# Scales of 4-bit codes: one transfer with a repeated source in place of eight

### What is the reference?

```python
x = L0_attn_u
...
x = x + gb * _L0_ffn_ref(h, L0_ffn_gate_w, L0_ffn_wg, L0_ffn_wu, L0_ffn_wd)     # experts
...
x = x + ga * _L1_attn_ref(h, ...)                                               # attention
h = _layernorm(x, axis=-1) * (1 + cb) + sb
x = x + gb * _L1_ffn_ref(h, L1_ffn_gate_W_packed, L1_ffn_gate_scales, ...)      # 4-bit MLP

def dequant_nvfp4(W_packed, scales, block=32):
    low = W_packed & 15
    high = W_packed >> 4 & 15
    idx = jnp.stack([low, high], axis=-1).reshape(N, -1)
    vals = NVFP4_LUT[idx]
    vals = vals.reshape(N, K // block, block) * scales[:, :, None]
```

### What does the change do?

The eight lines of scales of a gate or up chunk are read by one transfer whose source has a repeated dimension: eight lines, each read 16 times, onto 128 partitions. For a down chunk there are two such transfers, one for each half of the chunk's columns. The counts that VectorE waits for follow the number of transfers.

```diff
-        DEC_LOADS = [144 * len(range(n % 2, n + 1, 2)) for n in range(NQ)]
+        DEC_LOADS = [sum(32 if m < 8 else 48 for m in range(n % 2, n + 1, 2)) for n in range(NQ)]
...
                     sp.dma_start(pk[i].bitcast(i32), src[:, c * QC:(c + 1) * QC]).then_inc(pk_loaded[i], 16)
-                    for r in range(8):
-                        sp.dma_start(sc[i][16 * r:16 * r + 16, :], scales[r:r + 1, c * QC:(c + 1) * QC].to_broadcast([16, QC])).then_inc(pk_loaded[i], 16)
+                    sp.dma_start(sc[i], scales[:, c * QC:(c + 1) * QC].unsqueeze(1).to_broadcast([8, 16, QC])).then_inc(pk_loaded[i], 16)
                 else:
...
                     blocks = dsc.rearrange("(a r) b -> r a b", r=8)
-                    for r in range(8):
-                        sp.dma_start(sc[i][16 * r:16 * r + 16, :].rearrange("p (a b) -> p a b", b=DM),
-                                     blocks[r:r + 1, 2 * c:2 * c + 2, :].to_broadcast([16, 2, DM])).then_inc(pk_loaded[i], 16)
+                    for a in range(2):
+                        sp.dma_start(sc[i][:, a * DM:(a + 1) * DM], blocks[:, 2 * c + a, :].unsqueeze(1).to_broadcast([8, 16, DM]))\
+                            .then_inc(pk_loaded[i], 16)
```

### What does the profiler show before the change?

One profiled execution on the slowest core, in us unless ns is written; L12 is line 12 of the kernel. 1 busy time (PEld: TensorE's weight loads), 2 busy tenths in 40 slices (PEclk: granted clock), 3 DMA queues, 4 the chain that ended last, 5 costly groups with the idle time before them and its releaser, 6 DMA issues.

```text
span 669.9 us, 10108 instructions
## 1 busy us (share of the span) xinstructions
PE 585.9 (87%) x3395; PEld 454.9 (68%) x3408; DVE 467.2 (70%) x999; ACT 316.7 (47%) x967; POOL 164.8 (25%) x228
## 2 busy tenths in 40 slices
PE   2899799978997999594669999999998899989995
PEld 0554466667886888382557777778776788878884
DVE  5847768777999998536886898798555557653444
ACT  1764366642322333203599999999975311111110
POOL 1124801020100010167744214000004356400000
PEclk9899899998998999686779999999999999999999
DMA  8200150300365999933335145000000000000000
GB/s 304 104 1 0 36 162 16 106 1 2 116 187 151 289 287 288 343 90 96 93 62 60 29 41 64 1 1 0 1 1 1 0 1 1 1 31 2 1 1 31
DMA packets 23362, 50.33 MB, mean 75 GB/s; under 512 B 5520, under 2 KB 8720, under 8 KB 22800
## 3 DMA queue, kind: packets, MB, share of 16 engines
q1 hardware_dynamic: 18960, 37.10, 17.9%
q0 software_dynamic: 4352, 12.59, 9.2%
HBM read 44.43 MB, written 5.24 MB: 74 GB/s over the span
## 4 chain that ended last, share of the span: by engine, by line
PE 56%; DVE 20%; ACT 14%; issue 5%; DMA 4%; SPq 1%; ACTq 0%; DVEq 0%
PE bank L1869 13%; PE bank L1845 7%; ACT arena L738 4%; PE bank L1320 3%; DVE spot L1055 3%; PE bank L1499 3%; PE bank L1515 3%; PE bank L1578 2%; PE bank L1688 2%; PE bank L1743 2%; PE bank L1464 2%; DMA arena<-in_w 2%; ACT arena L520 2%; ACT arena L709 1%; PE bank L1629 1%
## 5 line engine op out<-in xcount | busy, mean ns | idle before, releaser
L844 ACT ACTIVATE arena<-bank 128x512 f32<-128x512 f32 x32 | 19.2, 599 | 115.8 <-PE bank L1869 115.8
L1291 DVE TENSOR_TENSOR arena<-arena,bank 128x512 f32<-128x512 f32 x32 | 22.0, 687 | 60.4 <-ACT arena L844 60.4
L1515 PE MATMUL bank<-spot,h_hi 128*128 128x256 f32 x224 | 56.5, 292 | 5.8 <-DVE spot L1055 5.7
L446 POOL TENSOR_TENSOR low<-arena,gu_hi 128x128 fp32r<-128x128 f32 x56 | 26.0, 495 | 124.1 <-DVE dn_hi L1240 124.1
L1515 PE MATMUL bank<-spot,h 128*128 128x256 f32 x224 | 54.9, 285 | 0.0
L1515 PEld LDWEIGHTS bank<-spot,h_hi 128*128 128x128 f32 x224 | 43.2, 193 | 11.5 <-DVE spot L1055 11.1
L1869 PE MATMUL bank<-h_hi,low 128*128 128x512 f32 x128 | 50.4, 393 | 0.0
L1869 PE MATMUL bank<-h_hi,gu_hi 128*128 128x512 f32 x112 | 44.7, 399 | 1.8 <-issue 0.9
L1869 PE MATMUL bank<-h_low,gu_hi 128*128 128x512 f32 x112 | 44.4, 396 | 0.0
L429 POOL DMA_INDIRECT arena<-expert_out,arena x32 | 32.7, 1022 | 46.0 <-DVE arena L1147 23.1
L575 ACT ACTIVATE arena<-bank,arena 128x256 f32<-128x256 f32 x32 | 16.3, 560 | 58.5 <-PE bank L1515 55.2
(11 more groups left out here) (322 smaller groups left out, 1662.2 us busy)
## 6 DMA issues: line engine op xcount, KB each, us to landing
arena<-in_wgu SPq DMA_DIRECT2D x32, 384.0 KB, 4.2
arena<-in_wd SPq DMA_DIRECT2D x32, 192.0 KB, 5.2
expert_out<-arena POOLq DMA_DIRECT2D x16, 256.0 KB, 5.4
arena<-in_w SPq DMA_DIRECT2D x1, 2048.0 KB, 10.1
arena<-in_wmod SPq DMA_DIRECT2D x1, 1536.0 KB, 14.6
arena<-in_w_in SPq DMA_DIRECT2D x1, 1288.0 KB, 8.5
arena<-in_x SPq DMA_DIRECT2D x1, 1024.0 KB, 5.4
arena<-in_wmod SPq DMA_DIRECT2D x1, 1024.0 KB, 11.5
```

Of the source, the lines that this page charges most:

```text
L446: pool.tensor_tensor(rounded(w[:, j, cols]), w[:, j, cols], rounded(gu_hi[i][:, a, j]), ALU.subtract)
L844: act.activation(gl[n % 3], bank[2 * (n % 3)][:, :], ACT.Gelu_apprx_tanh).then_inc(gl_ready, 1)
L1291: link(dve.tensor_tensor(it[n % 3], gl[n % 3], bank[2 * (n % 3) + 1][:, :], ALU.mult))
L1515: ins = pe.matmul(bank[g % 2][:, 2 * P * j:2 * P * (j + 1)], rounded(part[:, j * P:(j + 1) * P]), rounded(spot[g % 2][:, t, :]), start=t = ...
```

### How long did it take before?

| What | Value |
|---|---|
| Time, median of 3 runs (lowest to highest) | 673.79 us (672.9 to 674.56) |
| Span of the profiled execution | 669.9 us |
| PE, DVE, ACT, POOL busy, share of the span | 87%, 70%, 47%, 25% |
| DVE waiting for scales (down; up), whole stretch from 180 to 345 us | 1.6 us; 0.5 us |
| PE waiting for expert down weights | 3.8 us in two waits, and 1.8 us of weight loads (same waits) |
| 245 to 255 us: PE, DVE busy of 10 us; transfer share; GB/s | 10.00, 9.79; 1.03; 284 |
| 255 to 265 us | 10.00, 9.29; 1.06; 273 |
| 265 to 275 us | 6.23, 5.01; 1.09; 311 |
| 275 to 285 us | 6.25, 4.63; 1.00; 364 |
| Granted TensorE clock, 265 to 275, 275 to 285, 285 to 295 us | 0.85, 0.50, 0.80 |

### What happened to the run time?

The kernel needs nearly the same time, 0.43% more.

| | before | after |
|---|---|---|
| Median of 20 runs each (lowest to highest), us | 672.52 (670.41 to 676.64) | 675.63 (674.09 to 678.44) |
| Ratio, 95% interval | | 1.0043 (1.0028 to 1.0058) |
| Span of the profiled execution, us | 669.9 | 674.7 |

The change makes the kernel slower by 0.43%, some 3 us.

A forecast was written before the change was run, and what follows sets the result against it. VectorE and TensorE, each over 9 of 10 us busy, hide most of the gain; the stage's end lies on the path. 2.1 us at the gate plus 0.4 of VectorE's waits: 673.8 - 2.5 = 671.3 us, range 668.8 to 674.0.

The forecast's parts named there:

- the sum: Expert stage: 2.1 us at the gate, perhaps 0.4 us of VectorE's waits, nothing for earlier expert waits; 673.8 - 2.5 = 671.3 us.
- The rival: Scale loads on half the transfer engines: 256 KB takes 8.2 us or more, not 4.1; about 680 us; slower chance 0.10.
- The gain at SyncE: Expert stage: fewer scale issues on SyncE let later loads go out sooner, 2.5 us in all.
- a sooner issue of the next layer's weights: Stage's end: the issue at 270.21, gated by matmuls ending near 268.05, can move 2.1 us at most.
- 0.4 of VectorE's waits: While the experts run: perhaps 0.4 us won of VectorE's waits for scales, about 2 us in all.
- six fewer issues: SyncE, per chunk: two issues in place of eight, about 0.46 us each, give back 2.8 us per down chunk.

The follow-up runs named there:

- the form 8 x 2: The kernel before with each of the eight scale transfers of gate and up chunks reading its line as 8 x 2 repeats instead of 16; 678.51 us, ratio 1.0080.

### Why was the prediction wrong?

The forecast was 671.3 us (668.8 to 674.0), faster; measured were 675.63 us, slower than before by 3.1 us.

- **The step that failed: the sum has no term for transfers that land later.** The forecast reasoned that only the issues change, since bytes and line lengths stay, and added up what sooner issues give. Bytes and line lengths did stay (50.33 MB; only packets under 512 B became fewer). What changed is the outer count of the source, its slowest dimension: 8 lines in the new transfer, 16 in each one of before. In the changed kernel VectorE waits 5.4 us for scales instead of 2.1, the chunks follow each other every 7.1 us instead of 6.6, and the next layer's weights land 17.8 us after their issue instead of 14.0. The main cause of the loss is this outer count of 8: with it made 16 (each line laid out twice in memory) and the single transfer kept, the kernel took 670.89 us, 0.9971 of before, and the waits for scales were 0.2 us, the period 6.5 us and the landing of the next layer's weights 14.7 us; with 4 outer lines in each of two transfers it took 684.45 us, 1.0167 of before; with 8 and no repeated address 676.94 us, 1.0076 of before.
- **That the outer count acts through the number of DMA engines** is a reading: no view here says which engine moved a packet. The number of packets under 512 B fits one for each outer line of each scale transfer: 16 in the kernel before, 8 in the changed one. The Trainium skill, on the page "DMA: Bandwidth & Descriptors", section "Why a DMA increments its semaphore by 16 and not by 1", says that a transfer runs on the largest number of engines up to 16 that divides the slowest dimension of both its sides, and that, for transfers issued from SyncE, only the engines so used post a completion increment. The packet counts for outer counts of 16, 8 and 4 agree with it in every run.
- **Why the load matters, as an estimate from rows.** Per group of experts the profile's transfers are 1152 KB of expert weights, 256 KB of codes, 256 KB of stores and 256 KB of scales. Spread over 16 engines that is 120 KB each; with the scales on eight, these carry 104 + 32 = 136 KB. At the 298 GB/s of the stretch from 235 to 245 us of before (18.6 GB/s for each engine) 120 KB take 6.6 us and 136 KB 7.5 us. The periods measured were 6.6 us before and 7.1 us after. This gives the direction and not the size. The 298 GB/s are what the stage moved in its periods, so the 6.6 us are no test. At the 364 GB/s moved from 275 to 285 us the 136 KB would take 6.1 us, and nothing would be lost. And at 298 GB/s the 168 KB that four engines would carry with 4 outer lines take 9.2 us, where 7.9 were measured. How near their limit the engines were before (shares of 0.98 to 1.06) isn't shown.
- **The rival was named, with a chance of 0.10 and too large a time.** That a source of eight repeated lines is spread over half the transfer engines, so that scales come late by 1.5 us for each of four down chunks, was forecast to give 680 us. This is the mechanism that fits the runs. Its size was off: the down chunks' waits came to 3.1 us and not 6, the up chunks added 2.3 us that weren't foreseen, and 675.6 us resulted. The chance was the worse error: the shape of the new source stands in the diff, and the transfer engines' share of about 1 in this stretch was read before.
- **The gain at SyncE has its mechanism right, but its size is known only roughly, and not from this kernel.** The forecast was 2.5 us: 2.1 for a sooner issue of the next layer's weights, held back only until group 13 is multiplied, and 0.4 of VectorE's waits. Before, that issue came 2.16 us behind these matmuls; in the changed kernel it comes 0.04 us behind them, but the matmuls are late. One term was sized wrong: six fewer issues were to free 2.8 us per down chunk at 0.46 us each, and about 2.4 came free, as each of the two left takes 0.63 us. In the kernel with 16 outer lines the issue comes 0.05 us behind the matmuls, at 268.72 instead of 270.21 us; the fold of these weights, which waits for their landing, starts only 0.8 us sooner (283.86 against 284.62), as the landing takes 0.8 us longer. VectorE's waits for scales fall by 1.9 us there. The median is 1.9 us under that of before in the same comparison (670.89 against 672.82), and the interval of the ratio allows 0.3 to 3.6 us.
- **Where the loss ends up.** The profiled execution of the changed kernel is 0.9 us behind before any chunk is loaded. With that taken off, the fold of the next layer's weights starts 4.5 us later (289.99 against 284.62): 0.7 us from the later issue of the transfer it waits for (272.18 against 270.62), 3.8 us from its landing. The second tile of rows is combined only 2.3 us later (315.17 against 312.00), since VectorE waited 3.5 us for gathered rows there before and waits 1.7 us now: that wait hides 1.8 of the 2.2 us that are gone.

### What carries over to other kernels?

Before merging small transfers into one, look at the outer dimension of both sides: eight short transfers with 16 outer lines each were faster here (672.5 us) than one with 8 outer lines (675.6 us), and one with 16 outer lines was the fastest (670.9 us, against 672.8 for the eight in the same comparison). The page's line of packets gives a cheap test: in every run here the count under 512 B fits as many small packets for each scale transfer as its outer count. Where the DMA share was near 1, the transfers with 8 outer lines went with later landings of weights that nobody touched (9.3 us, against 6.8 with 16 outer lines and the same issues); with eight transfers of 8 outer lines each and a share of 0.70, these weights landed after 4.6 us.

### What else the runs showed

The form of a source has its price at the issue: one scale transfer of before holds SyncE 0.42 us in most issues (0.46 with the gap to the next), one of 8 lines read 16 times 0.63 us, one of 16 lines read 8 times 0.55 us in gate and up chunks, one of 4 lines read 16 times 0.56 us. It isn't the repeats, as 8 lines of 16 copies in memory, with nothing read twice, take 0.63 us too. Eight transfers of the form 8 x 2 took 5.7 to 6.2 us, enough to make SyncE the bound of the stage (678.51 us). And the profile lists no landing for the scale transfers of 8 and 4 outer lines, nor for anything that shares their semaphores (the codes, and in the kernel with the form 8 x 2 also the down chunks' scales of 16 lines), while with 16 outer lines it lists all of them; here a missing landing came with every outer count under 16.
